# Multiplying gathered corners in nine pieces instead of four, and moving some VectorE operands to PSUM

### Which function is being tuned?

```python
# layer 0: y = leaky(bn(1x1 conv)), xp = in-projection of y, t = leaky(bn(3x3 depthwise conv of y))
offset = einsum(t, off_w) + off_b
mask   = softmax(einsum(t, mask_w) + mask_b)            # over the 9 points of each of 4 groups
samp   = grid_sample(pad(xp), grid + offset)            # 4 corners, each with its bilinear weight
dout   = (samp * mask).sum(points)                      # 64 channels in each group
x2     = bn(inp + outproj(dout)); x3 = x2 * sigmoid(se(mean(x2)))
hmid   = leaky_relu(x3 @ fc1_w.T + fc1_b, 0.01)
return inp + hmid @ fc2_w.T + fc2_b
# layer 1: 3x3 convolution with rotated kernels. Layer 3: quantised 3x3, 1x11 and 11x1 convolutions.
# layer 2, per head: q = softmax(q, over the 64 of the head); k = softmax(k, over pixels)
context = k @ v.T; out = w_out @ (context.T @ q) + b_out; then a batch norm
```

### What was edited?

The number of multiplies of a unit goes by the stage that it stands in: six in `A2`, four in `L2a`, nine elsewhere. The accumulators of the depthwise convolution move from SBUF to PSUM. The leaky ReLU of `F2` is no longer computed by VectorE from ScalarE's biased copy alone: ScalarE writes 0.01 times the biased value, and VectorE takes the maximum of that and of the value in PSUM plus the bias, in two instructions of 512 elements instead of one of 1024; TensorE then waits for VectorE before it writes these PSUM banks again. The scaling of the softmax of q becomes four instructions of 512 elements instead of one of 2048.

```diff
-PARTS = 4
+PARTS = {"L2a": 4, "A2": 6}
@@
-        dwacc = [img1[:, TILES * 3 * PTS + h * CHUNK:TILES * 3 * PTS + (h + 1) * CHUNK] for h in range(2)]
+        dwacc = [PS[:, 2 * h + 1, :] for h in range(2)]
@@ TensorE, f2
-                            room(pe, "gZ", n * 4 + q)
+                            room(pe, "gB", n * 4 + q)
@@ ScalarE, f2
-                                          bias=fb[:, 2 * q + j:2 * q + j + 1])
+                                          bias=fb_low[:, 2 * q + j:2 * q + j + 1], scale=SLOPE)
@@ VectorE, unit
-                n = K2 * CORNERS // PARTS
-                for part in range(PARTS):
+                parts = PARTS.get(stream.part, K2)
+                n = K2 * CORNERS // parts
+                for part in range(parts):
                     rg = ring[:, g, part * n * GC:(part + 1) * n * GC].rearrange("p (k c) -> p k c", c=GC)
-                    weights = seg(wt, t * (PTS * CORNERS) + (g * PARTS + part) * n, n)
+                    weights = seg(wt, t * (PTS * CORNERS) + (g * parts + part) * n, n)
                     last = vec.tensor_tensor(rg, rg, weights.unsqueeze(2).to_broadcast([P, n, GC]), ALU.mult)
@@ VectorE, f2
-                            leaky(i2[6 + q % 2], i2[4 + q % 2]).then_inc(sem("gB"), 1)
+                            for j in range(2):
+                                half = slice(j * CHUNK, (j + 1) * CHUNK)
+                                last = vec.scalar_tensor_tensor(out=i2[6 + q % 2][:, half], in0=PS[:, 2 * (q % 2) + j, :],
+                                                                scalar=fb[:, 2 * q + j:2 * q + j + 1],
+                                                                in1=i2[4 + q % 2][:, half], op0=ALU.add, op1=ALU.max)
+                            last.then_inc(sem("gB"), 1)
@@ VectorE, L2, la
-                        vec.tensor_tensor(qs3, qs3, qsum.unsqueeze(2).to_broadcast([P, 32, DH]), ALU.mult).then_inc(sem("cQn"), 1)
+                        for s in range(SUBS):
+                            part = slice(s * HEADS, (s + 1) * HEADS)
+                            last = vec.tensor_tensor(qs3[:, part], qs3[:, part],
+                                                     qsum[:, part].unsqueeze(2).to_broadcast([P, HEADS, DH]), ALU.mult)
+                        last.then_inc(sem("cQn"), 1)
```

More of the change, by code:

```diff
@@ L172, in network_kernel @@
         ostats = sb("ostats", [P, KC * B * CHUNKS * 6])
-        sm = sb("sm", [P, 496])
+        sm = sb("sm", [P, 504])
         PS = ctx.enter_context(nc.psum_tensor("PS", [P, 8, 512], F32))
@@ L193, in network_kernel @@
         rsums = small(KC * CHUNKS)
-        fb = small(8)
+        fb, fb_low = small(8), small(8)
         a_hid, m_hid, ang, sin_c, cos_c, mod = small(1), small(1), small(2), small(2), small(2), small(2)
@@ L206, in network_kernel @@
         obn4 = small(2 * SETS)
-        assert used[0] <= 496, used[0]
+        assert used[0] <= 504, used[0]
         coef = cb[:, 0:KC * K2 * K2]
@@ L320, in __init__ @@
                 self.unit, self.turned, self.taken, self.left = unit, turned, {}, []
+                self.part = None
             def begin(self, part, gi, i):
-                self.left = []
+                self.left, self.part = [], part
                 if gi is not None:
@@ L1617, in F @@
                 dve.wait_ge(sem("fc1_shift"), b + 1)
-                vec.tensor_tensor(fb, PS[:, 5, 0:FC], v("fc1_b"), ALU.add)
+                link(vec.tensor_tensor(fb, PS[:, 5, 0:FC], v("fc1_b"), ALU.add))
+                vec.tensor_scalar(fb_low, fb, SLOPE, None, ALU.mult)
                 for k in range(KC):
```

### Where does the old version spend its time?

How to read it: one execution, slowest core, us unless ns; L and a number is a source line. 1 busy time by engine, 2 the same in 40 slices (tenths; PEclk the granted TensorE clock), 3 DMA queues, 4 the chain that set the end, 5 groups by cost and what they waited for, 6 DMA issues and landing times.

```text
span 7392.6 us, 45558 instructions
## 1 busy us (share of the span) xinstructions
PE 3808.3 (52%) x10560; PEld 2000.5 (27%) x10560; DVE 5174.9 (70%) x5212; ACT 1073.1 (15%) x1619; POOL 4743.2 (64%) x4676
## 2 busy tenths in 40 slices
PE   7142241341574516533764346426656652497968
PEld 4121120220221204311322124213223431243533
DVE  5778787786777668856777679767777976432546
ACT  2110000100111002211100022111101210111334
POOL 0777777777777777777777777777777777300000
PEclk9576675675787758766887678767878876698979
DMA  3453543634433333364433333554333345310047
GB/s 104 146 149 99 184 133 113 201 111 153 137 123 124 102 103 114 123 221 159 128 118 114 104 112 123 186 181 136 123 113 106 123 152 190 99 37 34 34 168 185
DMA packets 547458, 954.04 MB, mean 129 GB/s; under 512 B 284448, under 2 KB 349984, under 8 KB 531616
## 3 DMA queue, kind: packets, MB, share of 16 engines
q0 software_dynamic: 221184, 604.27, 26.2%
q1 hardware_dynamic: 326176, 348.65, 14.6%
HBM read 792.21 MB, written 160.37 MB: 129 GB/s over the span
## 4 chain that ended last, share of the span: by engine, by line
POOL 50%; issue 22%; PE 12%; DVE 9%; DMA 3%; ACT 1%; SPq 1%; DVEq 0%; POOLq 0%; ACTq 0%
POOL ring L371 50%; PE PS L692 11%; DVE ring L1340 3%; DVE dbuf L1346 2%; DMA img<-d_dram 2%; ACT img L1061 1%; DMA ring<-table,idx_stage 1%; DVE sm L1750 0%; DVE stats L1860 0%; POOL idx_stage L387 0%; SPq L593 0%; DMA img<-q_dram 0%; PE PS L789 0%; DMA o_dram<-img 0%; ACT wb_sb L1061 0%
## 5 line engine op out<-in xcount | busy, mean ns | idle before, releaser
L371 POOL DMA_INDIRECT ring<-table,idx_stage x4608 | 4714.6, 1023 | 1434.9 <-issue 1371.4
L1340 DVE TENSOR_TENSOR ring<-ring,wt 128x576 f32<-128x576 f32 x2048 | 1414.2, 753 | 992.8 <-DMA ring<-table,idx_stage 868.5
L1346 DVE TENSOR_REDUCE dbuf<-ring 128x64 f32<-128x2304 f32 x512 | 2070.2, 4043 | 31.4 <-DMA d_dram<-dbuf 3.3
L692 PE MATMUL PS<-img,wb_sb 128*128 128x512 f32 (+1 forms) x3328 | 1635.2, 652 | 471.0 <-DVE img L1405 299.6
L692 PE MATMUL PS<-img,wa_sb 128*128 (+1 forms) x1984 | 930.1, 630 | 620.9 <-DVE img L1724 244.9
L692 PEld LDWEIGHTS PS<-img,wb_sb 128*128 128x128 f32 x3328 | 689.5, 211 | 1382.7 <-issue 1088.9
L692 PEld LDWEIGHTS PS<-img,wa_sb 128*128 128x128 f32 x1984 | 396.9, 202 | 1124.6 <-issue 1064.5
L692 PE MATMUL PS<-sm,params 128*128 128x4 f32 (+1 forms) x32 | 9.1, 354 | 825.5 <-DVE sm L1384 761.0
L692 PE MATMUL PS<-wa_sb,cb 128*128 128x108 f32 (+1 forms) x1024 | 237.0, 397 | 370.9 <-DVE cb L1405 370.9
L789 PE MATMUL PS<-params,img 128*128 128x128 f32 x256 | 62.9, 426 | 691.2 <-DMA img<-d_dram 691.2
L1061 ACT ACTIVATE img<-PS,sm 128x512 f32<-128x512 f32 x384 | 247.8, 680 | 1090.1 <-PE PS L692 1090.1
(11 more groups left out here) (194 smaller groups left out, 2973.4 us busy)
## 6 DMA issues: line engine op xcount, KB each, us to landing
ring<-table,idx_stage POOLq DMA_INDIRECT x4608
table<-cb SPq DMA_DIRECT2D x64, 512.0 KB, 6.0
img<-y_dram SPq DMA_DIRECT2D x64, 512.0 KB, 6.5
q_dram<-img SPq DMA_DIRECT2D x32, 1024.0 KB, 4.2
img<-q_dram SPq DMA_DIRECT2D x32, 1024.0 KB, 6.2
img<-in_x SPq DMA_DIRECT2D x8, 2048.0 KB, 12.2
y_dram<-cb SPq DMA_DIRECT2D x64, 256.0 KB, 2.3
d_dram<-dbuf SPq DMA_DIRECT2D x128, 128.0 KB
```

What stands on the lines that cost most here:

```text
L371: nc.gpsimd.indirect_dma_start(out=ring[:, g, p * CORNERS * GC:(p + 1) * CORNERS * GC], out_offset=None, in_=tab[b], in_offset=bass.Indire ...
L692: return nc.tensor.matmul(o, l, r, start=start, stop=stop, **kw)
L1340: last = vec.tensor_tensor(rg, rg, weights.unsqueeze(2).to_broadcast([P, n, GC]), ALU.mult)
L1346: vec.tensor_reduce(dbuf[:, j, g * GC:(g + 1) * GC], ring[:, g, :].rearrange("p (k c) -> p c k", c=GC), AX_X, ALU.add).then_inc(sem("ring_ ...
```

### What were the times without the change?

| what | value |
|---|---|
| time, median of 3 runs | 7383.66 us (7372.89 to 7388.69) |
| profiled execution: its own time, and its span | 7394.4 us, 7392.6 us |
| VectorE (DVE) busy | 5174.9 us (70%) |
| GpSimd (POOL) busy | 4743.2 us (64%) |
| TensorE (PE) busy | 3808.3 us (52%) |
| ScalarE (ACT) busy | 1073.1 us (15%) |
| chain that ended last, by engine | POOL 50%, issue 22%, PE 12%, DVE 9% |
| GpSimd's waits for its own issue, for a free slot | 1371.4 us, 51.2 us |

### Faster or slower?

Run time went down by 1.5%.

The changed kernel takes 7273.93 us (median, 7262.24 to 7280.26), against 7382.7 us for the kernel before, run beside it: a ratio of 0.9851, with a 95% interval of 0.9835 to 0.9867. Its profiled execution took 7268.04 us, with a span of 7266.3 us, 126.3 us less than the span before. The medians lie 109 us apart: the profiled execution before was 12 us slower than its median, and the one after 6 us faster than its own, so about 17 of the 126 us are the spread from one execution to the next. The gain of 1.5% is clear of the noise.

A forecast was written before the change was run, and what follows sets the result against it. GpSimd's issue of 4608 gathers was taken to bound the kernel. Terms of 55, 26, 25 and 20 us made 126 us, less 11 us back, 115 us: 7269 us, between 7195 and 7340 us.

The forecast's parts named there:

- GpSimd's gathers are the bound, and every microsecond of their delay is on the chain: First gather to last: GpSimd issues 4608 gathers one behind the other, 1.023 us each, and any delay lengthens the kernel.
- Delay in all: Gathers starting under VectorE instructions with two full SBUF operands: about 0.075 us a gather, 350 us in all.
- The leaky ReLUs of the feed-forward part: F2 beside units: 96 leaky ReLUs each delay a gather about 0.6 us, none with one operand in PSUM: 55 us.
- The depthwise taps: Depthwise convolution: some 144 taps of 0.749 us, one gather in 1.25 us, 0.3 us each: 26 us removed.
- The scalings of q in four pieces: Beside units: 24 scalings of q each hold a gather 1.6 us, four short ones perhaps 0.6 us: 25 us saved.
- The multiplies: Multiplies of units: nine shorter ones let the first gather in sooner, perhaps 0.05 us saved in 368 units, 20 us.
- VectorE's added work off the chain: VectorE's extra work costs nothing itself, but units come free later and GpSimd waits more for slots: 11 us back.
- the sum of 115 us: Whole kernel: 126 us removed from gather delays, less 11 us back in waits for slots.
- The way to a slower kernel that was named: Gathers miss gaps between nine multiplies, PSUM operands still delaying: 220 us added against 25 us gained, 7580 us, chance 0.04.

### Why was the prediction right?

The main cause, shown: GpSimd issues 4608 gathers one behind the other, and a gather that starts under a VectorE instruction with two full operands in SBUF waits for the end of that instruction. In the kernel before, gathers were held for 360.0 us in all, nearly all of it in this way, after the change for 227.9 us: 132.1 us less, and the span of the profiled execution is 126.3 us shorter (109 us between the medians). When the changed kernel's multiplies were replaced by sums that read the slot alone, without the weights, they held gathers for 0.7 us instead of 163.5 us, and the kernel took 161 us less; with one long multiply for each unit they held them for 823.4 us, and the kernel took 592 us more.

The forecast was 7269 us, and 7273.93 us were measured. Point by point:

- That GpSimd's gathers are the bound, and every microsecond of their delay is on the chain: held. The stretch of gathers shrank by 128.7 us and the span by 126.3 us; the rest of the program, without gathers, kept its length to 2.4 us. A held gather ends about 0.82 us after the VectorE instruction, where the forecast read 0.9 us.
- Delay in all, estimated at 350 us: 360.0 us.
- The leaky ReLUs of the feed-forward part, 55 us off by moving one operand to PSUM: 39.7 us, and none of their hold is left. They held a gather for 0.42 us each, not 0.6 us; the four seen in a short stretch of the timeline were worse than the mean of all. Cutting them in two in SBUF, without PSUM, left 25.4 us of the hold and brought 16 us.
- The depthwise taps, 26 us: 26.7 us, in part by luck. The forecast had 144 taps and a gather every 1.25 us, so 86 held gathers; it is 192 taps, with 96 gathers, 0.28 us each. The taps' length did not change (749 and 751 ns), only the place of the accumulator did, which is read and written, so this hold went by the operand alone.
- The scalings of q in four pieces, 25 us: 15.6 us in gathers, since the old ones held 0.98 us of gathers each, not 1.6 us. Another 10 us came in GpSimd's copies of the next indices, which the forecast didn't count: the old scalings, of 2.3 us each, had held those copies for 10.5 us, the new ones for 0.3 us. That the two come to 25 us is luck.
- The multiplies, 20 us off by shorter pieces: 49 us. This is the term that was sized worst. The hold of a unit was 0.415 us in four pieces (0.35 us in the forecast) and is 0.290 us in nine, 0.125 us less and not 0.05 us. Nine pieces do take longer in sum (3.11 instead of 2.76 us) and meet a little more (2.14 instead of 2.01 gathers a unit), as foreseen; but the first gather of a unit waits 0.19 instead of 0.33 us, and the second waits 0.09 us in either form. The size wanders: with the pieces alone, and no operand moved, the hold was 0.240 us for a unit in nine pieces.
- VectorE's added work off the chain but for more waiting for free slots, 11 us back: 15.5 us, with VectorE 167 us busier.

The leaky ReLUs brought 15 us too little, the scalings 9 us too little in gathers, the multiplies 29 us more than forecast and the uncounted copies 10 us, so the misses partly cancelled, and the sum of 115 us stands beside 126 us between the profiled executions and 109 us between the medians. The mechanism was right; that the total came out within 5 us of the median is luck in part. Done apart, the pieces brought 26 us and the operands with the scalings of q 91 us; the sum, 117 us, agrees with the whole within the intervals. The pieces alone brought less time than the hold they took away from the multiplies, 61 us in that execution: 20 us of hold came back under leaky ReLUs that this kernel doesn't touch, for a reason that stays open, and 11.5 us as waits for slots.

The way to a slower kernel that was named, gathers that miss the gaps between nine multiplies together with operands in PSUM that hold gathers as before, did not come. The operands in PSUM held none, and missed gaps are rare: of 789 gathers that met nine multiplies 20 found no gap and waited for the last one, 2 us each and 40 us in all.

The Trainium skill's page "SBUF — State Buffer", in "Who interferes with whom", says that a VectorE instruction with two SBUF inputs contends with a GpSimd instruction that reads SBUF, and one with at most one SBUF input outside the two-port modes does not. The traces agree as to the inputs: 163.5 us of hold with two inputs, 0.7 us with one. The same section reports a probe in which `tensor_tensor` did not stall a DMA, and infers as the reason that making descriptors needs the write interface; here `tensor_tensor` stalled GpSimd's gathers, one of which took 2.69 us under a single long multiply instead of 0.95 us, and the measurement decides. These gathers take their row numbers from a tile in SBUF. Which of the gather's own accesses waits, no run here shows.

### What carries over to other kernels?

When GpSimd's DMA issue is the chain, look at the spread of its instruction times, not only at its waits: 945 ns undisturbed and 1023 ns on the mean, over 4608 gathers, was the whole lever, and it stood in no wait. Then count VectorE instructions with two full operands in SBUF that run beside it: put one operand in PSUM if the instruction can take it (the hold goes to zero at the same length), or cut the instruction so that gaps come sooner, as long as VectorE has the time (here VectorE got 167 us busier, and GpSimd's waits for slots grew by 15 us). A VectorE change can pay although VectorE gets busier, and one that saves VectorE time by longer instructions can cost 592 us.

### What did the runs show that was not expected?

- A gather that follows a held one falls into step with the pieces. Undisturbed gathers follow one another every 1.25 us. If one was let go at the end of a piece, two pieces of 0.67 us (of four) end 1.34 us later and four of 0.336 us (of nine) also 1.34 us later, so by this estimate both hold the next gather for 0.09 us; 0.09 us was measured for both. Six pieces, 0.472 us apart, have their third end 1.416 us later, 0.17 us by the same estimate, and there the second gather waited 0.154 us. The number of pieces is not a smooth knob.
- Sometimes a gather finds no gap at all. In the changed kernel's timeline one that starts 0.97 us into nine multiplies lasts until 0.82 us after the last of them (the second line):

```profile
2011.27 3.09 DVE L1343 TENSOR_TENSOR ring<-ring,wt 128x256 f32<-128x256 f32 x9
2012.24 2.94 POOL L373 DMA_INDIRECT ring<-table,idx_stage  x1 [0.30 <-issue]
```

This happened to 20 gathers of 789 under nine pieces and to 3 of 1027 under four in the kernel before. What decides it stays open; it costs 40 us of the 163.5 us that are left. With the pieces alone it happened to 9 gathers, for 18 us, 22 us less than here; in all, the nine pieces held 19 us less in that kernel.
- Instructions that sum along an axis never held a gather: some 1510 gathers began under the 4 us sums of units in the kernel before, and lost about 1 us together. But `tensor_scalar` over 1152 elements, with one operand in SBUF, held all nine gathers that met it, six by 0.22 us and three by 0.12 us; it runs in 760 ns, where `tensor_tensor` over 1152 elements takes 1350 ns or more. So one operand is not always harmless. The page "SBUF — State Buffer" of the Trainium skill says in the same section that `tensor_scalar` can enter a two-port mode and then contends, and that `tensor_reduce` never does on this chip. The holds agree with both; the mode itself no trace shows.
